# Scores on the 55 rows and maxima on the 54 stacked rows of their head, in two halves of the array's rows

## The chip, the cores and the metric

The kernel runs as one program on the 8 cores of a Trainium2 chip. Each core has TensorE (PE in the profile, its weight loads PEld), VectorE (DVE), ScalarE (ACT), GpSimd (POOL) and SyncE (SP), which issues transfers. The metric is the device time of the slowest core in microseconds. Before the change it is 1542.67 us, the median of 3 runs (1542.55 to 1545.51).

## The reference, cut to what matters

Four layers follow one another on `x` (2 batches of 1024 tokens, 288 channels, with a conditioning vector). Four cores share a batch; each does all its tokens up to layer 1 of attention and a quarter of them behind it. The first is a rotation. The other three, called layers 0, 1 and 2 of attention below, are each an attention with 16 heads of 18 channels and a feed-forward part.

```python
qkv = (h @ w_qkv + b_qkv).reshape(B, N, 3, nh, hd).transpose(2, 0, 3, 1, 4)
q, k, v = (qkv[0], qkv[1], qkv[2])
attn = jax.nn.softmax(jnp.einsum('bhqd,bhkd->bhqk', q, k) * hd ** (-0.5), axis=-1)
o = jnp.einsum('bhqk,bhkd->bhqd', attn, v).transpose(0, 2, 1, 3).reshape(B, N, C)
```

The second of the three (layer 1) also normalizes `q` and `k` per head. What is computed for each head is the product of queries and keys, the maximum of each query's row, the exponentials of the product less that maximum, and their weighting of the values. The kernel keeps the numbers in two parts, a high one that the array's fast float format holds and a low rest, and adds three products: high by high, low by high, high by low.

## The kernel before

**Tiling.** The function `attention` works through 4 units (n) of 4 heads. A unit in layers 0 and 1 has two halves of 512 queries, so there are 8 parts (g = 2n and 2n+1); in layer 2 each core owns 256 queries and there are 4 parts. A part has 8 steps, one for each tile of 128 keys. In a step TensorE computes the scores of the 4 heads for the next step (`scores`, L1180: pr 0 is heads 0 and 1, pr 1 heads 2 and 3, a PSUM bank for each head), then weights the values with the exponentials of this step (`weigh`, L1194), and between them it fills PSUM banks with other tasks (`fill`): projections of a later unit (`qk`, L1087), the values (`v`), and the maxima of the next part.

**The stacks.** The scores of a head need 54 rows: the 18 channels of the high queries, the low queries and the high queries again, against the high keys, the high keys and the low keys. A 55th row holds the negated maximum on the query side and ones on the key side. `qr` and `kr` hold them, heads 0 and 2 on rows 0 to 54, heads 1 and 3 on rows 64 to 118. The key stack has two heads in the same columns; the query stack has columns of its own for each head, zero on the other head's rows, so that a matmul over all 128 rows gives one head. GpSimd clears them (L861, L862). 24 transfers of SyncE fill the two stacks of a unit (`rows`, 12 for each, L769), after GpSimd has subtracted the low parts (L868, `stack_free`). In layer 2 GpSimd issues those of the keys. There are two pairs of stacks in layers 0 and 1 (unit n uses number n % 2), four in layer 2.

**The maxima.** A part needs for each of its 4 heads, 4 tiles of 128 queries and 2 halves of the keys a matmul of 512 columns and a VectorE maximum over it (L1155 and L1029, 32 in a part; in layer 2 half as many, L1149). They serve only as a shift of the exponent, so in layers 0 and 1 they are taken of the high queries and keys alone: `qz` holds the high queries of a half with zeros on the other heads' rows, four transfers fill it for each part (`alone`, L817), and it is multiplied by the unstacked high keys `kh`. In layer 2 they are taken of the stacks. When all 32 are there, VectorE joins the halves (L1042), TensorE turns the result (`turn`, L1158), VectorE negates it (L1033), and four transfers put it into row 55 of the query stack (`maxima`, L804).

**Order.** The class `Plan` writes one list of tasks for the opening and one for each step. TensorE, VectorE and ScalarE go through the same list in order, each doing its share. The maxima of part g begin 3 steps ahead of part g-1 and are spread over 8 steps, and the turn of part g-1 is the task just before the first maximum of part g. Tasks use three PSUM banks in turn. SyncE's queue in layers 0 and 1 is, for n = 1, 2, 3:

```python
alone(2 * n)
maxima(2 * n - 1)
rows(n)
alone(2 * n + 1)
maxima(2 * n)
```

Every engine works through its own queue in order, so whatever stands behind a waiting instruction waits too.

## Time and profile before

| what | us |
|---|---|
| median of the runs | 1542.67 |
| span of the profiled execution (slowest core, core 7) | 1538.1 |
| spans of the 8 cores | 1516.7 to 1538.1 |
| PE busy | 1293.9 (84%) |
| DVE busy | 892.4 (58%) |
| ACT busy | 666.6 (43%) |
| POOL busy | 290.2 (19%) |

The profile gives the span from the first to the last instruction; the runs' times hold in addition what lies around it. Durations below are from this one execution, on core 7. Its attention of layer 0 begins at 230.9 us and the projection behind it at 543.1; that of layer 1 lies from 880.5 to 1246.9, that of layer 2 from about 1357 to 1494.6. In rows of the timeline "x2" is two like instructions merged, with the time from the first one's start to the last one's end. A matmul's duration is longer than the time after which the next can start, so distances are read from start to start.

### The profile page before, as it was taken

The numbers are of one execution on the slowest core, as the hardware profiler recorded it, in microseconds if no ns is written. First come the engines' busy times: TensorE is split into PE (matmuls) and PEld (weight loads), VectorE is DVE, ScalarE is ACT, GpSimd is POOL, SyncE is SP. The second block draws the span as 40 slices with busy tenths as digits, with TensorE's granted clock in tenths as the row PEclk, the third lists the DMA queues.
The fourth block names the chain that finished last, engine by engine and source line by source line (L and its number), as shares of the span: only waits on it lengthen the run. The fifth ranks groups of instructions, "written<-read, shape, count | busy, mean of one in ns | idle before, by whom it ended". The sixth has DMA issues, their size and how long they took to land. (4 is left out here: it accounts for less than half of the span.)

```text
span 1538.1 us, 20284 instructions; the slowest of 8 cores (1516.7 to 1538.1 us)
## 1 busy us (share of the span) xinstructions
PE 1293.9 (84%) x7383; PEld 874.4 (57%) x7383; DVE 892.4 (58%) x2026; ACT 666.6 (43%) x1066; POOL 290.2 (19%) x246
## 2 busy tenths in 40 slices
PE   4778867899999977879899868999999956959895
PEld 1333436555555457778799755655555445956454
DVE  4777858576767253664633566565657345372624
ACT  2333315255556623222233343456565633344463
POOL 1001007000020022450500141101010021047313
PEclk9999968899999977877779888899999977989897
DMA  7212100111202033202000002020202031003120
GB/s 197 71 43 64 36 1 13 43 37 39 53 5 51 1 101 143 81 0 82 1 0 1 1 0 55 4 53 4 52 4 52 1 108 62 1 1 73 45 87 30
DMA packets 21434, 65.26 MB, mean 42 GB/s; under 512 B 6890, under 2 KB 10946, under 8 KB 19416
## 3 DMA queue, kind: packets, MB, share of 16 engines
q1 hardware_dynamic: 19032, 60.43, 13.8%
q0 software_dynamic: 2304, 3.54, 1.0%
q8 instruction: 59, 0.97, 0.3%
q14 instruction: 39, 0.32, 0.1%
HBM read 42.54 MB, written 0.33 MB: 28 GB/s over the span
## 5 line engine op out<-in xcount | busy, mean ns | idle before, releaser
L1029 DVE TENSOR_REDUCE a_stats<-a_psM 128x1 f32<-128x512 f32 x520 | 332.6, 684 | 131.2 <-PE a_psM L1155 114.4
L894 ACT ACTIVATE a_shared<-a_psS 128x1024 f32<-128x1024 f32 (+1 forms) x320 | 285.6, 937 | 209.6 <-PE a_psS L1180 208.9
L1180 PE MATMUL a_psS<-a_qr,a_kr 128*128 128x512 f32 (+1 forms) x640 | 191.7, 391 | 4.7 <-DMA a_qr<-a_mh 3.6
L1669 DVE TENSOR_TENSOR g_gl<-g_g,g_gh 128x512 fp32r<-128x512 f32 (+1 forms) x99 | 79.6, 805 | 197.8 <-ACT g_g L1637 197.6
L1155 PE MATMUL a_psM<-a_kh,a_qz 128*128 128x512 f32 x469 | 180.2, 429 | 8.2 <-ACT a_t L955 4.2
L1194 PE MATMUL a_psO<-a_shared,a_v 128*32 128x512 f32 (+1 forms) x1280 | 159.8, 572 | 1.0 <-ACT a_shared L894 1.0
L1155 PEld LDWEIGHTS a_psM<-a_kh,a_qz 128*128 128x128 f32 x469 | 82.7, 190 | 114.4 <-DVE a_stats L1029 85.5
L1180 PEld LDWEIGHTS a_psS<-a_qr,a_kr 128*128 128x128 f32 x640 | 115.2, 194 | 47.6 <-ACT a_shared L894 19.4
L1636 ACT ACTIVATE g_gh<-g_psU,f_b1e 128x512 fp32r<-128x512 f32 (+1 forms) x63 | 41.5, 659 | 127.8 <-PE g_psU L1698 127.7
L1713 PE MATMUL g_psA<-f_W2H,g_gh 128*128 128x288 f32 x234 | 73.1, 313 | 14.6 <-DVE g_gl L1669 7.7
L449 PE MATMUL r_psR<-r_A,r_sel 128*128 128x288 f32 (+42 forms) x128 | 43.9, 425 | 46.3 <-DVE r_A L355 39.0
L278 ACT ACTIVATE r_scr<-r_psR 64x288 f32<-64x288 f32 (+31 forms) x64 | 24.4, 382 | 119.4 <-PE r_psR L449 119.4
L1713 PE MATMUL g_psA<-f_W2L,g_gh 128*128 128x288 f32 x234 | 72.5, 310 | 0.0
L1713 PE MATMUL g_psA<-f_W2H,g_gl 128*128 128x288 f32 x234 | 72.5, 310 | 0.0
L458 PE MATMUL r_psZ<-r_wc,r_silu 96*1 96x387 f32 x144 | 57.8, 491 | 7.3 <-DMA r_bc<-in_b_cond 7.3
L1636 ACT ACTIVATE g_gh<-g_psU,g_b1e 128x512 fp32r<-128x512 f32 x36 | 24.8, 689 | 89.6 <-PE g_psU L1698 89.6
L1451 PE MATMUL p_ps<-early_wp,room 128*128 128x288 f32 x144 | 48.3, 504 | 12.2 <-DVE early_wp L1369 8.8
L1713 PEld LDWEIGHTS g_psA<-f_W2H,g_gh 128*128 128x128 f32 x234 | 47.8, 204 | 18.7 <-DVE g_gl L1669 9.1
L1376 POOL TENSOR_TENSOR f_W1L<-f_raw,f_W1H 128x2304 fp32r<-128x2304 f32 x3 | 15.8, 5257 | 210.4 <-ACT f_W L1475 210.4
L1194 PEld LDWEIGHTS a_psO<-a_shared,a_v 128*32 128x32 f32 x1280 | 25.6, 109 | 51.3 <-issue 39.1
L1698 PE MATMUL g_psU<-f_XH,f_W1H 128*128 128x512 f32 (+1 forms) x126 | 42.6, 424 | 13.8 <-ACTq L1626 13.8
L1713 PE MATMUL g_psA<-g_W2H,g_gh 128*128 128x288 f32 x144 | 45.0, 312 | 9.7 <-DVE g_gl L1669 9.7
(323 smaller groups left out, 2543.8 us busy)
## 6 DMA issues: line engine op xcount, KB each, us to landing
r_wc<-in_w_cond SPq DMA_DIRECT2D x8, 1306.1 KB
f_raw<-in_w SPq DMA_DIRECT2D x5, 1728.0 KB, 9.3
f_raw<-in_w SPq DMA_DIRECT2D x6, 1296.0 KB, 12.0
room<-in_wqkv SPq DMA_DIRECT2D x3, 2304.0 KB, 10.4
a_qr<-a_qh SPq DMA_DIRECT2D x64, 72.0 KB
a_kr<-a_kh SPq DMA_DIRECT2D x64, 72.0 KB
a_qz<-a_qh SPq DMA_DIRECT2D x64, 36.0 KB
a_qr<-a_ql SPq DMA_DIRECT2D x32, 72.0 KB
```

Source lines behind the costliest of these rows:

```text
L449: pe.matmul(psR[:, s:W], sel[:, :], A[:, s:W], start=True, stop=True).then_inc(row, 1)
L458: r = pe.matmul(psZ[0:NB, (p + c) % 2, 0:CC], silu[:, f, :], wc[:, p, f, c * CC:(c + 1) * CC], start=(f == 0), stop=(f == 2))
L894: act.activation(probs[kt % 2][:, 2 * pr:2 * pr + 2, :], psS[:, 2 * pr:2 * pr + 2, 0:QW], ACT.Exp, scale=SCALE).then_inc(ex, 1)
L1029: r = dve.tensor_reduce(mx[:, e // CPB, e % CPB:e % CPB + 1], ps, AX, ALU.max)
L1155: r = pe.matmul(ps, qz[:, h, t * P:(t + 1) * P], kh[unit % 2][:, keys], start=True, stop=True)
L1180: r = pe.matmul(psS[:, h, 0:QW], kr[n % STACKS][:, h // 2, kt * P:(kt + 1) * P], qr[n % STACKS][:, h, half * QW:(half + 1) * QW], start=Tr ...
L1194: r = pe.matmul(psO[HP * h:HP * (h + 1), 0:QW], v[:, kt, n * P + HP * h:n * P + HP * (h + 1)], probs[kt % 2][:, h, :], start=(kt == 0), st ...
L1451: r = pe.matmul(ps[:, n % 4, 0:C], o, wpg[:, q, :], start=(q == 0), stop=(q == QUADS - 1))
L1636: act.activation(gh[:, g % GS, :], psU[:, g % GS, 0:ch], func, bias=bias)
L1669: dve.tensor_tensor(gl[:, g % GS, :], g32[:, g % GS, :], gh[:, g % GS, :].bitcast(F32), ALU.subtract).then_inc(glow, 1)
L1698: r = pe.matmul(psU[:, g % GS, 0:ch], lhs, rhs, start=(a == 0), stop=(a == len(terms) - 1))
L1713: r = pe.matmul(psA[:, t, 0:C], lhs[:, h % GS, cols], rhs[e % 2][:, kt, :], start=(kt == 0 and a == 0), stop=(kt == KT - 1 and a == 2))
```

## The change

The query stack gets the layout of the key stack: two heads in the same columns, one on rows 0 to 54 and one on rows 64 to 118. A score matmul names only the 55 rows of its head, so that a head uses one half of the array's rows. The maxima of all layers are taken of the stacks, on their first 54 rows, and run through the heads 0, 1, 2, 3 in turn instead of all tiles of a head first. Gone are the zero-padded copy `qz` with its transfers and its clearing, and the clearing of the query stacks. The high queries have two buffers. `Plan` is as before, so every task stands where it stood. In SyncE's queue the calls of `alone` are taken out and the rest keeps its order.

```diff
--- before.py
+++ after.py
@@ -652,6 +652,7 @@
     MROW = 3 * HD
+    rows_of = lambda h, n: slice(64 * (h % 2), 64 * (h % 2) + n)
     f = lambda ap: ap.bitcast(F32)
@@ -676,12 +677,11 @@
         t32 = None if norm else sb("t32", [P, SLOTS, CH])
-        qh = [sb(f"qh{i}", [P, queries], F32R) for i in range(STAGE)]
+        qh = [sb(f"qh{i}", [P, queries], F32R) for i in range(2)]
         ql = [sb(f"ql{i}", [P, queries], F32R) for i in range(STAGE)]
...
         kl = [sb(f"kl{i}", [P, SEQ], F32R) for i in range(STAGE)]
-        qz = None if few else sb("qz", [P, 4, QW], F32R)
-        qr = [sb(f"qr{i}", [P, 4, queries], F32R) for i in range(STACKS)]
+        qr = [sb(f"qr{i}", [P, 2, queries], F32R) for i in range(STACKS)]
         kr = [sb(f"kr{i}", [P, 2, SEQ], F32R) for i in range(STACKS)]
@@ -705,12 +705,11 @@
             sem(n) for n in ("small", "w_hi", "w_lo", "wv_lo", "stat", "mv", "std", "rstd", "xn"))
-        filled, dve_served, act_served, comb, hi_ok, lo_ok, zeros_ok, ones_ok, one_ok, sc, ex, pv, u_ok, dev_ok = (
-            sem(n) for n in ("filled", "dve_served", "act_served", "comb", "hi", "lo", "zeros", "ones", "one", "sc", "ex", "pv", "u", "dev"))
+        filled, dve_served, act_served, comb, hi_ok, lo_ok, ones_ok, one_ok, sc, ex, pv, u_ok, dev_ok = (
+            sem(n) for n in ("filled", "dve_served", "act_served", "comb", "hi", "lo", "ones", "one", "sc", "ex", "pv", "u", "dev"))
         qr_in = [sem(f"qr_in{i}") for i in range(STACKS)]
...
         m_in = [sem(f"m_in{i}") for i in range(STACKS * HALVES)]
-        z_in = [sem(f"z_in{h}") for h in range(4)]
         block = ph.enter_context(nc.Block())
@@ -718,11 +717,16 @@
+        def max_tile(e):
+
+            pair, h = divmod(e, 4)
+            return h, pair // CPB, pair % CPB
+
         def staged(n, j, high):
...
             if kind == "q":
-                t = (qh if high else ql)[n % STAGE]
+                t = qh[n % 2] if high else ql[n % STAGE]
             else:
@@ -759,23 +763,23 @@
             else:
-                eng.wait_ge(ones_ok, 2 * (n + 1))
-
-        def stack_rows(eng, n, stacks, per_head, blocks, done):
+                eng.wait_ge(ones_ok, n + 1)
+
+        def stack_rows(eng, n, stacks, blocks, done):
...
                     at = 64 * (h % 2) + HD * a
-                    eng.dma_start(f(stacks[n % STACKS][at:at + HD, h // (2 // per_head), :]), f(src[HP * h:HP * h + HD, :])).then_inc(
+                    eng.dma_start(f(stacks[n % STACKS][at:at + HD, h // 2, :]), f(src[HP * h:HP * h + HD, :])).then_inc(
                         done[n % STACKS], 16)
...
         def stack_queries(eng, n):
-            hi, lo = qh[n % STAGE], ql[n % STAGE]
-            stack_rows(eng, n, qr, 2, (hi, lo, hi), qr_in)
+            hi, lo = qh[n % 2], ql[n % STAGE]
+            stack_rows(eng, n, qr, (hi, lo, hi), qr_in)
...
             hi, lo = kh[n % 2], kl[n % STAGE]
-            stack_rows(eng, n, kr, 1, (hi, hi, lo), kr_in)
+            stack_rows(eng, n, kr, (hi, hi, lo), kr_in)
@@ -801,20 +805,8 @@
                     row = 64 * (h % 2) + MROW
-                    sp.dma_start(f(qr[n % STACKS][row:row + 1, h, half * QW:(half + 1) * QW]).rearrange("o (t c) -> o t c", c=P),
+                    sp.dma_start(f(qr[n % STACKS][row:row + 1, h // 2, half * QW:(half + 1) * QW]).rearrange("o (t c) -> o t c", c=P),
                                  f(mh[h * TPW:(h + 1) * TPW, :])).then_inc(m_in[g % (STACKS * HALVES)], 16)
-
-            def alone(g):
-
-                n, half = divmod(g, HALVES)
-                if g == 0:
-                    sp.wait_ge(zeros_ok, 1)
-                wait_high(sp, n, half)
-                for h in range(4):
-                    if g:
-                        after(sp, "max", g - 1, (h + 1) * CPB * TPW - 1)
-                    head = slice(HP * h, HP * h + HD)
-                    sp.dma_start(f(qz[head, h, :]), f(qh[0][head, half * QW:(half + 1) * QW])).then_inc(z_in[h], 16)
@@ -836,15 +828,11 @@
             else:
-                alone(0)
                 rows(0)
-                alone(1)
                 maxima(0)
                 for n in range(1, QUADS):
-                    alone(2 * n)
                     maxima(2 * n - 1)
                     rows(n)
-                    alone(2 * n + 1)
                     maxima(2 * n)
@@ -852,13 +840,10 @@
         def _(pool):
-            if not few:
-                pool.memset(f(qz[:, :, :]), 0.0).then_inc(zeros_ok, 1)
             low_weights(pool, w_lo, 0)
...
                 for i in (range(STACKS) if n == 0 else ()) if norm else range(n, min(n + 1, STACKS)):
-                    pool.memset(f(qr[i][:, :, :]), 0.0).then_inc(ones_ok, 1)
                     pool.memset(f(kr[i][:, :, :]), 1.0).then_inc(ones_ok, 1)
@@ -904,12 +889,7 @@
                 kind, c, w = TILES_QK[j]
-                if kind == "q" and n >= STAGE:
-                    if not few:
-                        for h in range(4):
-                            act.wait_ge(z_in[h], 16 * ((n - 1) * HALVES + c + 1))
-                    wait_stacked(act, n - STAGE)
-                elif n >= 2:
+                if n >= 2:
                     wait_stacked(act, n - 2)
@@ -1026,7 +1006,8 @@
                         dve.wait_ge(comb, n)
-                    r = dve.tensor_reduce(mx[:, e // CPB, e % CPB:e % CPB + 1], ps, AX, ALU.max)
+                    h, t, c = max_tile(e)
+                    r = dve.tensor_reduce(mx[:, h * TPW + t, c:c + 1], ps, AX, ALU.max)
                 elif kind == "turn":
@@ -1046,7 +1027,7 @@
                 if norm:
-                    dve.wait_ge(ones_ok, 4)
+                    dve.wait_ge(ones_ok, 2)
                 dve.memset(f(bv), 0.0).then_inc(one_ok, 1)
@@ -1141,18 +1122,12 @@
                     unit, half = divmod(n, HALVES)
-                    h, t, c = e // (CPB * TPW), e // CPB % TPW, e % CPB
+                    h, t, c = max_tile(e)
                     tokens, keys = slice(half * QW + t * P, half * QW + (t + 1) * P), slice(c * CH, (c + 1) * CH)
-                    if few:
-                        if e == 0:
-                            wait_stacked(pe, unit)
-                        r = pe.matmul(ps, qr[unit][:, h, tokens], kr[unit][:, h // 2, keys], start=True, stop=True)
-                    else:
-                        if e == 0:
-                            wait_high(pe, unit, NT - 1)
-                        if t == 0 and c == 0:
-                            pe.wait_ge(z_in[h], 16 * (n + 1))
-                        r = pe.matmul(ps, qz[:, h, t * P:(t + 1) * P], kh[unit % 2][:, keys], start=True, stop=True)
+                    if e == 0:
+                        wait_stacked(pe, unit)
+                    rows, i = rows_of(h, MROW), unit % STACKS
+                    r = pe.matmul(ps, qr[i][rows, h // 2, tokens], kr[i][rows, h // 2, keys], start=True, stop=True)
                 elif kind == "turn":
@@ -1177,8 +1152,9 @@
                         after(pe, *plan.bank_user[plan.opened[RING + h]])
-                    r = pe.matmul(psS[:, h, 0:QW], kr[n % STACKS][:, h // 2, kt * P:(kt + 1) * P],
-                                  qr[n % STACKS][:, h, half * QW:(half + 1) * QW], start=True, stop=True)
+                    rows = rows_of(h, MROW + 1)
+                    r = pe.matmul(psS[:, h, 0:QW], kr[n % STACKS][rows, h // 2, kt * P:(kt + 1) * P],
+                                  qr[n % STACKS][rows, h // 2, half * QW:(half + 1) * QW], start=True, stop=True)
                 r.then_inc(sc, 1)
...
             def weigh(at):

```

TensorE's queue in layer 0, about the turn of part 1 (L1158 before, L1133 after). Numbers behind names are buffers: `a0_kr1` and `a0_qr1` are the stacks of unit 1. Semaphores are shown by the number's first user: `r_sent1` and `r_w_in1` are here the counts of transfers into the stacks of unit 1, `r_dve_done` counts VectorE's tasks. Before:

```order
L1155 MATMUL a0_psM<-a0_kh0,a0_qz 128x512 [waits r_dve_done]
L1158 MATMUL a0_psM<-ident,a0_top 16x128 [waits r_nd,r_dve_done]
L1180 MATMUL a0_psS<-a0_qr0,a0_kr0 128x512 [waits r_c_got]
L1180 MATMUL a0_psS<-a0_qr0,a0_kr0 128x512
L1155 MATMUL a0_psM<-a0_kh1,a0_qz 128x512 [waits a0_z_in0,r_x_out,r_dve_done]
L1180 MATMUL a0_psS<-a0_qr0,a0_kr0 128x512 [waits r_c_got]
L1180 MATMUL a0_psS<-a0_qr0,a0_kr0 128x512
```

And after the change:

```order
L1130 MATMUL a0_psM<-a0_kr0,a0_qr0 128x512 [waits r_dve_done]
L1133 MATMUL a0_psM<-ident,a0_top 16x128 [waits r_nd,r_dve_done]
L1156 MATMUL a0_psS<-a0_qr0,a0_kr0 128x512 [waits r_c_mm]
L1156 MATMUL a0_psS<-a0_qr0,a0_kr0 128x512
L1130 MATMUL a0_psM<-a0_kr1,a0_qr1 128x512 [waits r_sent1,r_w_in1,r_dve_done]
L1156 MATMUL a0_psS<-a0_qr0,a0_kr0 128x512 [waits r_c_mm]
L1156 MATMUL a0_psS<-a0_qr0,a0_kr0 128x512
```

No task moved. The first maximum of part 2 waited for a transfer into the padded copy, and now waits for those into both stacks of unit 1.

SyncE's queue in layer 0, from the transfers of the maxima of part 0 to the first of the stacks of unit 1. Before (L817 is the padded copy of part 2):

```order
L804 DMA a_qr<-a_mh 1x4x128 x4
L817 DMA a_qz<-a_qh 18x512 x4
L804 DMA a_qr<-a_mh 1x4x128 x4
L769 DMA a_qr<-a_qh 18x1024
L769 DMA a_qr<-a_ql 18x1024
```

And after the change:

```order
L808 DMA a_qr<-a_mh 1x4x128 x8
L773 DMA a_qr<-a_qh 18x1024
L773 DMA a_qr<-a_ql 18x1024
```

The copy of part 2 is gone from the queue. The stacks of unit 1 stand where they stood, behind the transfers of the maxima of part 1.

## Rows read from the trace of the kernel before

**Rows 1.** The page's costliest groups: line, engine, names, count | busy, mean | idle before.

```profile
L1029 DVE TENSOR_REDUCE a_stats<-a_psM 128x1 f32<-128x512 f32 x520 | 332.6, 684 | 131.2 <-PE a_psM L1155 114.4
...
L1180 PE MATMUL a_psS<-a_qr,a_kr 128*128 128x512 f32 (+1 forms) x640 | 191.7, 391 | 4.7 <-DMA a_qr<-a_mh 3.6
```

**Rows 2.** Busy times in a window: window, PE, PEld, DVE, ACT, POOL, clock, DMA.

```profile
475.00:500.00 25.00, 23.92 (x154) 12.84 (x146) 19.48 (x34) 15.12 (x17) 0.00 (x0) 1.00 0.10 25
```

**Rows 3.** Timeline, one step of layer 0: start, duration, engine, line, names, count.

```profile
400.69 1.06 PE L1194 MATMUL a_psO<-a_shared,a_v 128*32 128x512 f32 x8
...
401.68 0.73 PE L1155 MATMUL a_psM<-a_kh,a_qz 128*128 128x512 f32 x2
...
402.22 2.48 DVE L1029 TENSOR_REDUCE a_stats<-a_psM 128x1 f32<-128x512 f32 x4 [0.56 <-PE a_psM L1155]
402.25 0.63 PE L1180 MATMUL a_psS<-a_qr,a_kr 128*128 128x512 f32 x2
...
402.72 0.39 PE L1155 MATMUL a_psM<-a_kh,a_qz 128*128 128x512 f32 x1
...
402.92 1.94 ACT L894 ACTIVATE a_shared<-a_psS 128x1024 f32<-128x1024 f32 x2 [0.50 <-PE a_psS L1180]
...
403.73 1.06 PE L1194 MATMUL a_psO<-a_shared,a_v 128*32 128x512 f32 x8
```

**Rows 4.** Timeline, layer 0, the turn of part 1 and SyncE's queue after it.

```profile
328.69 0.27 PE L1158 MATMUL a_psM<-ident,a_top 128*16 128x128 f32 x1 [1.08 <-DVE a_top L1042]
...
329.26 0.40 PE L1155 MATMUL a_psM<-a_kh,a_qz 128*128 128x512 f32 x1
...
329.31 2.49 SPq L804 DMA_DIRECT2D a_qr<-a_mh  x4
331.90 0.77 SPq L769 DMA_DIRECT2D a_qr<-a_qh  x1
...
349.04 0.70 SPq L769 DMA_DIRECT2D a_kr<-a_kl  x1
...
357.09 2.49 SPq L804 DMA_DIRECT2D a_qr<-a_mh  x4
...
393.41 2.48 SPq L804 DMA_DIRECT2D a_qr<-a_mh  x4
```

**Rows 5.** Timeline of PE, a matmul of 33 rows between full ones.

```profile
266.91 0.39 PE L1087 MATMUL a_psM<-a_W,a_X 128*128 128x512 f32 x1
267.23 0.50 PE L1132 MATMUL a_psM<-a_bv,a_one 33*128 33x512 f32 x1
267.65 0.73 PE L1155 MATMUL a_psS<-a_kh,a_qz 128*128 128x512 f32 x2
```

**Rows 6.** Timeline, layer 2, transfers of the first maxima and the first scores.

```profile
1422.61 3.20 SPq L804 DMA_DIRECT2D a_qr<-a_mh  x4
...
1427.12 1.19 PE L1180 MATMUL a_psS<-a_qr,a_kr 128*128 128x256 f32 x4 [3.61 <-DMA a_qr<-a_mh]
```

**Rows 7.** Timeline, openings: first maximum and last stacking command of layers 0, 1.

```profile
263.43 1.16 PE L1155 MATMUL a_psS<-a_kh,a_qz 128*128 128x512 f32 x4 [1.40 <-ACT a_t L955]
...
282.23 0.70 SPq L769 DMA_DIRECT2D a_kr<-a_kl  x1
...
936.57 0.47 PE L1155 MATMUL a_psS<-a_kh,a_qz 128*128 128x512 f32 x1 [3.34 <-ACT a_sq L955]
...
954.92 0.70 SPq L769 DMA_DIRECT2D a_kr<-a_kl  x1
```

**Rows 8.** Busy times in windows of the opening of layer 0, as rows 2.

```profile
282.00:284.00 2.00, 0.00 (x0) 0.00 (x0) 2.00 (x5) 0.00 (x0) 0.00 (x0) 1.00 0.42 102
...
294.00:296.00 2.00, 2.00 (x6) 1.54 (x5) 0.00 (x0) 0.41 (x1) 0.00 (x0) 0.52 0.00 0
```

**Rows 9.** Timeline, opening of layer 0: VectorE's normalization and GpSimd's clearing.

```profile
240.78 0.94 DVE L995 TENSOR_SCALAR a_v<-x,a_mv,a_rstd 128x288 f32<-128x288 f32 x1
...
242.96 3.56 POOL L861 MEMSET a_qr<- 128x4096 f32 x1
...
243.27 3.41 DVE L995 TENSOR_SCALAR a_v<-x,a_mv,a_rstd 128x288 f32<-128x288 f32 x1
```

## The prediction

> **What bounds the kernel now.** I read the page first, then the busy times by windows of 25 us, then the timeline of one step of an attention, of its SyncE queue and of the openings. The work that the change touches sits in three attentions: layer 0 from about 230 to 542 us, layer 1 from 880 to 1240, layer 2 from 1357 to 1493. In the page the reader is to see that VectorE's maxima cost 684 ns each and wait mostly for the matmul that feeds them, and that the score matmuls wait for almost nothing [rows 1]. In the steady stretch PE is busy 23.92 of 25 us at full clock, DVE 19.48, ACT 15.12 [rows 2]: TensorE bounds the steps, VectorE is next.
>
> One step (from one weighting of the values to the next) runs from 400.69 to 403.73, 3.04 us [rows 3]. In it are eight matmuls of 512 columns, four scores and four maxima, which follow one another at 0.235 us (402.25 to 402.72 for two), and the weighting, which holds PE for 0.99 us (400.69 to 401.68). DVE takes four maxima in 2.48 us, ACT two exponentials in 1.94 [rows 3]. Eight such steps make a part: from the maxima command at 329.31 to that at 357.09 is 27.8 us, to 393.41 another 36.3, since four projections are in it [rows 4].
>
> **The change, part by part.**
>
> *Pairs in the array.* A matmul on rows 0 to 54 and the next on rows 64 to 118 can run beside each other. No row of before shows this for rows; what it shows is that four matmuls into four groups of 32 columns do so: eight of the weighting's, 512 columns each, are through in 0.99 us [rows 3]. So the bounds of a pair are 0.235 us (full) and 0.47 (none). I take 0.235, the row nearest in kind. By the new order a step is score pair, one maximum, score pair, one maximum, weighting, two maxima. The single maximum behind a pair delays the next pair, the other joins no partner; I count 5 places of 0.235 for the 8 of before, 0.705 us a step, 5.6 a part of 8 steps.
> The projections and the sums stay on all rows, so the array changes its division more often. A 33-row matmul between full ones shows the price: 266.91 to 267.65 is 0.74 us for two places of 0.235, 0.27 for going there and back [rows 5]. One pair of such changes in a plain part, five in one with projections.
> A plain part then needs on PE 27.8 - 5.6 + 0.3 = 22.5 us; DVE needs 19.48/25 x 27.8 = 21.7. With two engines so near each other and three banks between them I take 24.0, so 3.8 saved; a part with projections saves 5.6 - 1.35 = 4.3. In layer 0: first part 4, four plain 15.2, two with projections 8.6, the last (no maxima left, ACT's 1.94 a step is near) 1.5, sum 29. In layer 1, where four parts carry extra work, 4 + 4 x 4.3 + 2 x 3.8 + 1.5 = 30. Layer 2 has 32 steps of half the width, which wait more for transfers; at most 64 x 0.12 (scores) + 32 x 0.235 (maxima) = 15, I take 5. Together -64. Bounds: 0, and 112 x 0.705 + 16 x 0.47 + 15 = 102.
> The Trainium skill, TensorE: Matmul & The Clock Gate, section Packing small matmuls, states that different row groups run at once and gives 3.07 times for four of them. By that efficiency, an estimate, a pair would take about 0.3 us, the gain would be some 20 us less and the sum about 1680.
>
> *The maxima wait for the stacks.* This is the large term. Before, the maxima of part 2n read the zero-padded copy, whose four transfers stand on SyncE's queue ahead of everything of that unit. Now the first of them waits for all 24 stacking transfers of unit n, and on SyncE these stand behind the four transfers of the maxima of part 2n-1, which wait for the turn (transpose and negation) of that part. On TensorE the first maximum of part 2n stands right behind that turn, with one score pair between. So nothing can hide them. Before: turn at 328.69, first maximum of part 2 at 329.26, the four transfers at 329.31, stacking from 331.90, its last command at 349.04 for 0.70 [rows 4]. From its last command to use I take 2.0 us, from the maxima's transfers in layer 2: four in 3.20 from 1422.61, the scores go at 1427.12, 1.3 behind the end [rows 6]; the stacks are larger. PE then waits from 329.3 to 349.74 + 2.0 = 351.7, 22.4 us. Behind the waiting matmul stand all scores, the weighting and the projections, so ACT and DVE stop too, and nothing makes it up. It happens for n = 1, 2, 3 in layers 0 and 1, six times: +134. Bounds: 19.3 each (28 commands of 0.69 alone) and 25, so 116 and 150.
>
> *The first unit.* In the openings the same wait has no turn ahead: the first maximum began at 263.43 and at 936.57; the last stacking command was at 282.23 and 954.92 [rows 7]. With 0.70 + 2.0 it can now begin at 284.9 and 957.6: +21.5 and +21.0, together +42 (36 to 44). DVE then runs its 32 maxima as before. Layer 2's maxima already read the stacks: 0.
>
> *The clock.* After a wait PE ran at 1.2 GHz: without any work from 282 to 284, at a clock of 1.00, it then worked without a gap and still shows 0.52 at 294 to 296 [rows 8]. After each of the eight waits the first steps run so. Something like 7 us of steps at 4.3 us (double PE work) instead of 2.7 loses 2.5 us; six times, and 1 for each opening, where DVE sets the pace: +17. Bounds 0 and 40 (5 us each).
>
> *The memsets.* POOL loses the clearing of the padded copy and of the query stacks. Beside them DVE's normalization stretches: 3.41 us beside a memset of 3.56 instead of the 0.94 of one just before [rows 9], and that chain feeds the opening. There is one such place in layer 0 and there are two in layer 1. Each gives back 2.5 to 3; with the padded copy's memset, which comes first of all, layer 0 gains 3.8, layer 1 6.5, layer 2 with its quarter-size stacks 1.5; together -12. Bounds 0 and -17. The 64 transfers of the copy leave SyncE's queue; behind them stood only the maxima's transfers, for which TensorE didn't wait in layers 0 and 1: 0. The second buffer of the high queries spares ScalarE a wait for the stacks of the unit before, which land some 20 us ahead of its next projection (349.74 against the part that begins at 357.09): 0.
>
> **Sum.** The profiled span is 1538.1 us and the median of the runs 1542.67, so 4.6 lie around the span; I add them and work from 1542.7. 1542.7 + 134 + 42 + 17 - 64 - 12 = 1660. Ends of all terms together: 1542.7 + 116 + 36 - 102 - 17 = 1576, and 1542.7 + 150 + 44 + 40 + 12 (changes of division) = 1789.
>
> **Rivals.**
> *No pairing*: matmuls in the two halves follow one another as before. For it: no row shows row halves together; against: the column groups. The 64 us are gone: 1724. Chance 0.12.
> *A clock that stays low*: with pairs PE is busy for less of each step, and it falls to 1.2 GHz inside the steps too, not just behind the waits. For it: 2 us without work were enough to be followed by the low clock [rows 8]; against: in the steps PE never stops so long [rows 3]. A quarter of the 112 steps at 4.3 instead of 3.0 us costs 36, with pauses between some 30: 1690. Chance 0.15.
> *More of the pairing comes through*: PE and DVE interlock without loss, a plain part takes 22.5 and the pauses restart warm: gain 90 instead of 64, 10 less for the clock: 1624. Chance 0.1.
> *Not slower*: the waits turn out short, because the 28 commands of SyncE follow one another faster when they don't share the stretch with a working PE. The eight waits together cost 176 of a net +117, so each must shrink from 22 to 7 us, 28 commands in about 5 us, 0.2 each: that is the point. Against it: the 23 intervals from 331.90 to 349.04 are 0.745 each, and one command alone takes 0.70 [rows 4, 7], whatever PE does. Time then 1540. Chance 0.02.
> The forecast itself, with its own spread from the bounds of wait and gain, has 0.61: 1635 to 1685. The range over the cases, leaving out the far ends: 1612 to 1712.
>
> The bound between same and different is 0.2%, 3 us, what a measurement of this kernel can tell. Only the last rival reaches it or passes it: faster 0.01, same 0.01, slower 0.98.
>
> **What would show it.** Right: six stretches of about 22 us in layers 0 and 1 in which PE, DVE and ACT have nothing and SyncE issues stacking transfers, each ended by a transfer into a stack; first maxima near 281 and 951 (the waits less what the memsets give); steps of about 2.7 us; DVE no longer stretched to 3.41. Wrong: maxima of an even part that start within a few us of the turn; pairs whose second matmul starts 0.235 behind the first; steps still at 3.04; a clock of 0.5 in the middle of a part.

## The result, and the profile after

The changed kernel takes 1712.6 us, median of 5 runs (1700.40 to 1781.87); the two longest are disturbed and left out of the comparison: 1.1078 times the time of before, 95% interval 1.0998 to 1.1158. It is slower by 10.8%, some 166 us, where 1660 (plus 117) was forecast. The profiled execution has a span of 1698.7 us against 1538.1, plus 160.6. Its slowest core is core 1; the times of the views below are of core 7 where they say so, which was also the core read of before. After the change the maxima stand in L1130 and L1010 (L1155 and L1029 before), the scores in L1156, the weighting in L1170, the transfers in L773 and L808.

From the page of the kernel after (columns as in [rows 1]):

```profile
span 1698.7 us, 20118 instructions; the slowest of 8 cores (1669.3 to 1698.7 us)
PE 1272.5 (75%) x7383; PEld 809.1 (48%) x7383; DVE 885.0 (52%) x2026; ACT 665.7 (39%) x1066; POOL 268.3 (16%) x236
L1010 DVE TENSOR_REDUCE a_stats<-a_psM 128x1 f32<-128x512 f32 x520 | 330.2, 683 | 260.2 <-PE a_psM L1130 247.2
L1130 PE MATMUL a_psM<-a_kr,a_qr 54*128 54x512 f32 x520 | 201.8, 511 | 146.6 <-DMA a_kr<-a_kl 133.0
L1156 PE MATMUL a_psS<-a_qr,a_kr 55*128 55x512 f32 (+1 forms) x640 | 159.4, 446 | 8.4 <-ACT a_shared L879 3.8
L1130 PE MATMUL a_psS<-a_kr,a_qr 54*128 54x512 f32 x56 | 19.9, 524 | 48.2 <-DMA a_kr<-a_kl 47.6
```

A maximum costs VectorE what it did [rows 1], but TensorE now stands 133.0 us in front of the maxima inside the layers and 47.6 in front of those of the openings, each time for the last transfer into the key stack. The first is the term 134 of the prediction. The second holds the 42 and the idle time that the first maxima of before had too, 1.40 and 3.34 us [rows 7]: 47.6 less these is 42.9. Here is one of the six places, in the timeline of core 7 (start, length, engine and line, idle time before it and what ended it); it answers to [rows 4]:

```profile
346.57 0.27 PE L1133 MATMUL a_psM<-ident,a_top 128*16 128x128 f32 x1 [1.08 <-DVE a_top L1023]
346.77 0.50 PE L1156 MATMUL a_psS<-a_qr,a_kr 55*128 55x512 f32 x2
...
347.18 2.42 SPq L808 DMA_DIRECT2D a_qr<-a_mh  x4
349.71 0.77 SPq L773 DMA_DIRECT2D a_qr<-a_qh  x1
...
366.85 0.70 SPq L773 DMA_DIRECT2D a_kr<-a_kl  x1
369.52 0.76 PE L1130 MATMUL a_psM<-a_kr,a_qr 54*128 54x512 f32 x1 [22.25 <-DMA a_kr<-a_kl]
```

In order these are the turn, one pair of scores, the four transfers of the maxima, 24 stacking transfers 0.74 apart, and, 2.0 us behind the end of the last command, the first maximum. TensorE had nothing to do for 22.25 us.

The next rows are stretches of core 7 (columns as in [rows 2]; the number behind the five busy times is the granted clock, 1.00 being 2.4 GHz). They are the first part of layer 0, a part with a pause, one with projections, a plain one, then the pause itself, what follows it, and a piece of the projection part:

```profile
302.20:346.60 44.40, 40.26 (x158) 21.06 (x158) 20.61 (x34) 20.52 (x25) 5.10 (x4) 0.84 0.00 1
346.60:395.90 49.30, 25.45 (x170) 10.98 (x170) 21.41 (x36) 16.22 (x17) 0.00 (x0) 0.72 0.15 36
395.90:432.60 36.70, 33.45 (x197) 16.17 (x198) 21.84 (x36) 21.08 (x25) 5.13 (x4) 0.91 0.08 22
566.40:591.20 24.80, 23.26 (x169) 9.87 (x170) 21.41 (x36) 16.11 (x17) 0.00 (x0) 1.00 0.01 2
347.00:369.00 22.00, 0.26 (x2) 0.00 (x0) 0.15 (x1) 1.02 (x1) 0.00 (x0) 0.51 0.32 81
370.00:375.00 5.00, 5.00 (x21) 1.98 (x18) 3.14 (x6) 1.84 (x2) 0.00 (x0) 0.51 0.00 0
410.00:414.00 4.00, 4.00 (x14) 2.77 (x12) 1.89 (x3) 1.13 (x2) 0.00 (x0) 0.50 0.00 0
```

The parts of before, in the same order, took 43.9, 27.8, 36.3 and 27.8 us:

```profile
284.80:328.70 43.90, 41.54 (x158) 24.47 (x159) 20.60 (x34) 20.61 (x25) 5.13 (x4) 0.88 0.02 6
328.70:356.50 27.80, 26.72 (x170) 14.49 (x171) 21.54 (x36) 16.11 (x17) 0.00 (x0) 1.00 0.28 70
356.50:392.80 36.30, 33.35 (x198) 19.71 (x199) 22.10 (x36) 21.07 (x25) 5.15 (x4) 1.00 0.09 26
484.70:512.50 27.80, 26.72 (x169) 14.46 (x170) 21.54 (x36) 16.10 (x17) 0.00 (x0) 1.00 0.01 3
```

The pause part lost 21.5 and the plain part gained 3.0, about as forecast. The first part and the part with projections were to gain 4 and 4.3 and gained nothing on this core (the medians are further below). In both the clock is lower than before: at 410 to 414 it is half (1.2 GHz), in the middle of a part, 40 us behind the last pause.

A plain step of the changed kernel at the full clock, TensorE and VectorE of core 7:

```profile
571.41 0.50 PE L1130 MATMUL a_psM<-a_kr,a_qr 54*128 54x512 f32 x2
571.75 0.40 PE L1156 MATMUL a_psS<-a_qr,a_kr 55*128 55x512 f32 x2
571.95 2.49 DVE L1010 TENSOR_REDUCE a_stats<-a_psM 128x1 f32<-128x512 f32 x4 [0.21 <-PE a_psM L1130]
571.99 0.39 PE L1130 MATMUL a_psM<-a_kr,a_qr 54*128 54x512 f32 x1
571.99 0.61 PE L1156 MATMUL a_psS<-a_qr,a_kr 55*128 55x512 f32 x2
572.69 0.50 PE L1130 MATMUL a_psM<-a_kr,a_qr 54*128 54x512 f32 x1
573.12 1.06 PE L1170 MATMUL a_psO<-a_shared,a_v 128*32 128x512 f32 x8
```

Matmuls on different halves do run side by side: a maximum and a score both start at 571.99, and the two scores of 571.75 hold TensorE for 0.24 us together. The eight matmuls take 5 places (starts one behind another): two maxima, two scores, a maximum with a score, a score, a maximum. The prediction counted 5 as well, but grouped them otherwise. The step is 2.70 us, where before had 3.04.

### The profile page after: what moved, and what is told of

Its sections match the earlier page's. It is cut to its first block and busy times, and to the rows that moved or that the text cites. A ratio compares the mean times of both kernels' runs of the same rounds, so it can differ in the third digit from the quotient of the medians.

```text
span 1698.7 us, 20118 instructions; the slowest of 8 cores (1669.3 to 1698.7 us)
## 1 busy us (share of the span) xinstructions
PE 1272.5 (75%) x7383; PEld 809.1 (48%) x7383; DVE 885.0 (52%) x2026; ACT 665.7 (39%) x1066; POOL 268.3 (16%) x236
## 5 line engine op out<-in xcount | busy, mean ns | idle before, releaser
L1010 DVE TENSOR_REDUCE a_stats<-a_psM 128x1 f32<-128x512 f32 x520 | 330.2, 683 | 260.2 <-PE a_psM L1130 247.2
L1130 PE MATMUL a_psM<-a_kr,a_qr 54*128 54x512 f32 x520 | 201.8, 511 | 146.6 <-DMA a_kr<-a_kl 133.0
L1130 PEld LDWEIGHTS a_psM<-a_kr,a_qr 54*128 54x128 f32 x520 | 85.4, 207 | 299.6 <-issue 149.4
L1645 DVE TENSOR_TENSOR g_gl<-g_g,g_gh 128x512 fp32r<-128x512 f32 (+1 forms) x99 | 89.3, 906 | 194.4 <-ACT g_g L1613 194.3
L1170 PE MATMUL a_psO<-a_shared,a_v 128*32 128x512 f32 (+1 forms) x1280 | 173.2, 616 | 0.9 <-ACT a_shared L879 0.9
L1156 PE MATMUL a_psS<-a_qr,a_kr 55*128 55x512 f32 (+1 forms) x640 | 159.4, 446 | 8.4 <-ACT a_shared L879 3.8
L1156 PEld LDWEIGHTS a_psS<-a_qr,a_kr 55*128 55x128 f32 x640 | 88.8, 214 | 43.0 <-ACT a_shared L879 24.1
L449 PE MATMUL r_psR<-r_A,r_sel 128*128 128x288 f32 (+42 forms) x128 | 43.9, 425 | 45.5 <-DVE r_A L355 38.3
L1010 DVE TENSOR_REDUCE a_stats<-a_psS 128x1 f32<-128x512 f32 x56 | 35.4, 679 | 74.1 <-PE a_psS L1130 48.3
L1612 ACT ACTIVATE g_gh<-g_psU,g_b1e 128x512 fp32r<-128x512 f32 x36 | 24.8, 689 | 89.4 <-PE g_psU L1674 89.4
L1130 PE MATMUL a_psS<-a_kr,a_qr 54*128 54x512 f32 x56 | 19.9, 524 | 48.2 <-DMA a_kr<-a_kl 47.6
L853 POOL TENSOR_TENSOR a_ql<-a_sq,a_qh 128x512 fp32r<-128x512 f32 x8 | 10.1, 1276 | 282.9 <-ACT a_sq L935 282.9
```

Source lines behind the costliest of these rows:

```text
L449: pe.matmul(psR[:, s:W], sel[:, :], A[:, s:W], start=True, stop=True).then_inc(row, 1)
L1010: r = dve.tensor_reduce(mx[:, h * TPW + t, c:c + 1], ps, AX, ALU.max)
L1130: r = pe.matmul(ps, qr[i][rows, h // 2, tokens], kr[i][rows, h // 2, keys], start=True, stop=True)
L1156: r = pe.matmul(psS[:, h, 0:QW], kr[n % STACKS][rows, h // 2, kt * P:(kt + 1) * P], qr[n % STACKS][rows, h // 2, half * QW:(half + 1) * QW ...
L1170: r = pe.matmul(psO[HP * h:HP * (h + 1), 0:QW], v[:, kt, n * P + HP * h:n * P + HP * (h + 1)], probs[kt % 2][:, h, :], start=(kt == 0), st ...
L1612: act.activation(gh[:, g % GS, :], psU[:, g % GS, 0:ch], func, bias=bias)
```

## The experiments

The numbers by part below are medians over the eight cores of one profiled execution. A change of division is a change, from one matmul to the next, between all 128 rows of the array and one half of them. "Layer 0", "layer 1" and "layer 2" are the time from the first turn of an attention to its last weighting. For before they are 248.9, 269.9 and 68.4 us, for after 311.0, 336.6 and 63.3.

### The wait alone

```diff
 (in before, layers 0 and 1)
                         if e == 0:
-                            wait_high(pe, unit, NT - 1)
+                            wait_stacked(pe, unit)
```

> The kernel before with one edit: the first maximum of a unit waits for the unit's stacked rows (as after), nothing else. Theory A (the time of the change is six pauses in the middle and two later openings, and the halves take something back): a pause part of after is 49.3 us where a plain part of after is 24.8, so a pause costs 24.5; six are 147, the two openings 21.5 + 21.0 and a clock restart of 1 each, sum about +191, so 1734 us, above the changed kernel's 1700. Steps stay at 3.04 us. Rival B (the halves bring nothing by themselves, so that the wait alone is all of the difference): +158 to +162, so about 1703. Rival C (most of the loss is not the wait but the two matmuls of a pair sharing something): under 1650.

Measured 1.1261 (1.1207 to 1.1315) times before, some 194 us more, against 191 expected; steps stay at 3.04. Layers 0 and 1 take 322.8 and 346.4, layer 2 68.4 as before. So the wait costs more than the whole change, and all that the halves and the dropped memsets give back is about 28 us (by the two intervals, 13 to 43). Theory A held, B and C fell. The parts of this kernel, core 7, in the same order as above:

```profile
307.30:348.00 40.70, 38.44 (x157) 22.50 (x158) 20.61 (x34) 20.61 (x25) 5.16 (x4) 0.96 0.02 4
348.00:400.30 52.30, 28.89 (x169) 15.11 (x170) 21.55 (x36) 16.22 (x17) 0.00 (x0) 0.77 0.15 37
400.30:436.70 36.40, 33.44 (x199) 19.79 (x199) 22.10 (x36) 21.08 (x25) 5.16 (x4) 1.00 0.12 26
578.10:605.80 27.70, 26.66 (x169) 14.39 (x169) 21.55 (x36) 16.11 (x17) 0.00 (x0) 1.00 0.01 3
```

Against this kernel the changed one gains 3.0 in the pause part and 2.9 in the plain part, nothing on this core in the projection part (0.7 by the cores' median), and loses 3.7 in the first. The clock of the projection part is 1.00 here, although a pause of the same length stands ahead of it. The pauses are not why it falls there.

### Stacks begun earlier and on two queues

```diff
 (in after)
                 for n in range(1, QUADS):
-                    maxima(2 * n - 1)
-                    rows(n)
+                    rows(n)            # the queries' 12 alone
+                    maxima(2 * n - 1)
 (GpSimd, all layers; in layer 1 the keys of unit 1 wait for the last task "v" of unit 0)
-                if few:
-                    stack_free(pool, n)
-                    stack_keys(pool, n)
+                stack_free(pool, n)
+                stack_keys(pool, n)
```

> The changed kernel, with the stack transfers of the keys issued from GpSimd's queue in all layers (12 of 24), and the 12 of the queries on SP's queue ahead of the maxima of part 2n-1 instead of behind them. Theory A (a pause is the issue of 24 transfers one behind another, 0.75 us each, begun only behind the turn): both queues start when the low parts are done (339.1, 429.6, 514.0 in layer 0, where the turns were at 346.6, 432.6, 517.0; 5 to 9 us ahead of the turn in layer 1), and end 9 us later. Pauses shrink from 22 to 2 to 9 us, openings get 9 us shorter each: about 106 + 18 off, so 1580 (1565 to 1610). Rival B (the transfers are bound by the DMA engines or the memory, not by the queue that issues them, so two queues take as long as one): only the earlier start helps, 3 to 9 us a pause, about 1660.

Measured 1.0504 (1.0476 to 1.0532), 1615 us: some 90 us better than after, but 35 short of theory A. The six pauses shrink from 22 us to 10 on average, in layer 0 to 8.2, 12.2 and 12.2. The timeline of core 7 at the second pause:

```profile
411.05 2.67 SPq L773 DMA_DIRECT2D a_qr<-a_qh  x2
411.21 0.99 POOL L773 DMA_DIRECT2D a_kr<-a_kh  x2
...
413.76 2.30 SPq L773 DMA_DIRECT2D a_qr<-a_ql  x1
414.14 0.99 POOL L773 DMA_DIRECT2D a_kr<-a_kh  x2
415.12 0.50 POOL L773 DMA_DIRECT2D a_kr<-a_kl  x1
416.11 3.96 SPq L773 DMA_DIRECT2D a_qr<-a_qh  x2
420.11 0.70 SPq L773 DMA_DIRECT2D a_qr<-a_ql  x1
...
425.71 0.76 PE L1129 MATMUL a_psM<-a_kr,a_qr 54*128 54x512 f32 x1 [12.22 <-DMA a_qr<-a_qh]
```

GpSimd issues its twelve in 0.50 us each and ends at 415.6, but beside them most of SyncE's commands take 1.3 to 2.3 us instead of 0.70, and so do the two behind them (3.96 us from 416.11). So theory A's 9 us for twelve became 14.3 (409.45 to 423.78), and now the queries come last. From the first command to the first maximum the 24 take 16.3 us, where one queue took 19.8: the second queue gives 3.5 us a pause, and the rest of the gain comes from starting ahead of the turn and of the maxima's transfers. The pause is a matter of when and how the transfers are issued; where the delay of SyncE's commands arises the trace doesn't show.

### No neighbours in different halves

```diff
 (in after)
-    rows_of = lambda h, n: slice(64 * (h % 2), 64 * (h % 2) + n)
+    rows_of = lambda h, n: slice(64 * (h // 2), 64 * (h // 2) + n)
 (stacks, transfers and the row of maxima likewise; column block h % 2)
-            pair, h = divmod(e, 4)
+            h, pair = divmod(e, CPB * TPW)
```

> The changed kernel, with heads 0 and 1 in the lower half of the rows and heads 2 and 3 in the upper one, and the maxima head by head: scores and maxima still on 55 and 54 rows, but neighbours lie in the same half. Theory A (a pair in two halves runs side by side, and that makes a plain step 2.70 us instead of 3.04): steps go back to about 3.0, plain parts to 27.5, and the time is 1700 + 15 to 25, about 1720. Rival B (fewer rows, or the queue's fewer transfers, give the shorter step): steps stay at 2.70 and the time at 1700.

Measured 1.1629 (1.1578 to 1.168), 1806 us. Both theories fell: A on the step, B on the time. Steps at the full clock are 2.70 us as with pairs, and the plain part of core 1 takes 25.1. But layers 0, 1 and 2 take 338.4, 368.3 and 89.2, with a clock of 0.72 to 0.82 in the first two and 0.51 in the third. The step by the timeline of core 1:

```profile
597.45 0.73 PE L1130 MATMUL a_psM<-a_kr,a_qr 54*128 54x512 f32 x2
597.79 0.49 PEld L1156 LDWEIGHTS a_psS<-a_qr,a_kr 55*128 55x128 f32 x4
597.98 2.48 DVE L1010 TENSOR_REDUCE a_stats<-a_psM 128x1 f32<-128x512 f32 x4 [0.21 <-PE a_psM L1130]
```

VectorE works 2.48 of 2.70 us and waits 0.21 for the first maximum behind the weighting. It is the bound. Pairs are not wholly gone: where a maximum or a score stands next to one of the other half they still run together, so that by the starts 6 places of 0.235 are left, where after has 5. The last three experiments test this reading.

### Scores in halves, maxima on all rows, and the mirror of it

```diff
 (in before)
-                    r = pe.matmul(psS[:, h, 0:QW], kr[n % STACKS][:, h // 2, ...],
-                                  qr[n % STACKS][:, h, ...], start=True, stop=True)
+                    r = pe.matmul(psS[:, h, 0:QW], kr[n % STACKS][rows, h // 2, ...],
+                                  qr[n % STACKS][rows, h, ...], start=True, stop=True)
```

> The kernel before, with only the scores on 55 rows in two halves; the zero-padded copy, the maxima on 128 rows and their order are as before. Theory A (a step of 2.70 us is four maxima of VectorE at 0.68, which any six or fewer places of matmuls allow; and maxima on 128 rows keep the clock up): plain steps 2.70 us or near it, clock above 0.93 in layers 0 and 1; 14 parts save 1 to 3 us each, so 1515 (1500 to 1530), faster than before. Rival B (the order of the maxima or the stacks behind them made the step shorter, not the pairs of scores): steps 3.04, 1538. Rival C (55 rows of the scores are enough to bring the clock down): clock of layers 0 and 1 below 0.9 and 1550 or more.

Measured 1.0506 (1.0445 to 1.0567), 1612 us, and steps of 3.39 us at the full clock: longer than before's 3.04, although the two scores of a pair now run side by side. All three theories fell on the step, and C on the clock too, which is 0.89 to 0.98 in layers 0 and 1. Weight loads of core 1 in one step (PEld is the engine that loads them):

```profile
518.49 0.19 PEld L1182 LDWEIGHTS a_psS<-a_qr,a_kr 55*128 55x128 f32 x2 [0.37 <-issue]
518.92 0.19 PEld L1156 LDWEIGHTS a_psM<-a_kh,a_qz 128*128 128x128 f32 x1 [0.25 <-issue]
519.35 0.18 PEld L1182 LDWEIGHTS a_psS<-a_qr,a_kr 55*128 55x128 f32 x2 [0.25 <-issue]
519.79 0.19 PEld L1156 LDWEIGHTS a_psM<-a_kh,a_qz 128*128 128x128 f32 x1 [0.25 <-DVE a_stats L1030]
520.22 0.16 PEld L1196 LDWEIGHTS a_psO<-a_shared,a_v 128*32 128x32 f32 x8 [0.25 <-issue]
```

Wherever the rows change between 128 and a half, the loader stands idle for 0.25 us or more and the next matmul starts 0.43 behind the last instead of 0.235: each change costs 0.20 us, and there are four more of them in a step. In before and after, scores and maxima share one division and in a plain step such gaps stand only at the weighting. The Trainium skill, TensorEngine Tiling (Array Packing), section Tiling Modes, says that a change of the tiling mode drains TensorE, a change of tile alone doesn't; the trace agrees in what it shows, 0.20 us for each change of division and none between the two halves (571.75 to 571.99 above). To see the rule apart from the scores' rows I put the maxima in halves (on the padded copy, as in the kernel "everything on 64 rows" below) and the scores back on all rows:

```diff
 (in the kernel "everything on 64 rows")
-                    rows = rows_of(h, 64)
+                    rows = slice(0, P)
```

> The same kernel with its scores on all 128 rows again, so that only the maxima are in halves: a mirror of the one in which only the scores were. Theory A (each change between 128 rows and halves costs about 0.2 us, visible as 0.25 us of idle weight load with nothing to wait for, where two weight loads of one division overlap the matmul before): four changes a step again, plain steps 3.3 to 3.5 us although there are pairs, third layer slower than before's 68 us, and the time near 1600. Rival B (it was the scores' rows, not the changes): steps below 3.04, about 1520.

Measured 1.0665 (1.0632 to 1.0698), 1637 us, steps of 3.60 us. Theory A held in kind; its step was 0.1 to 0.3 too short.

### Maxima on 18 rows, without waits

```diff
 (in after, layers 0 and 1)
                     if e == 0:
-                        wait_stacked(pe, unit)
-                    rows, i = rows_of(h, MROW), unit % STACKS
-                    r = pe.matmul(ps, qr[i][rows, h // 2, tokens], kr[i][rows, h // 2, keys], ...)
+                        wait_high(pe, unit, NT - 1)
+                    rows, i = slice(HP * h, HP * h + HD), unit % 2
+                    r = pe.matmul(ps, qh[i][rows, tokens], kh[i][rows, keys], ...)
 (ScalarE, before it writes the projections of unit n, n >= 2)
                     wait_stacked(act, n - 2)
+                    if not few:
+                        after(act, "max", HALVES * (n - 1) - 1, NMX - 1)
```

> The changed kernel's scores on 55 rows in halves, but in layers 0 and 1 the maxima are taken of the unstacked high queries and keys, 18 rows of each head where they lie (from rows 0, 32, 64 and 96), so without a padded copy and without a wait for stacked rows. Seen so far: the grant of the clock goes with the rows that the matmuls use. In the third layer, where no pause differs, it is 0.90 to 0.95 on 128 rows (68 us), 0.68 to 0.84 on pairs of 54 and 55 rows (63 to 70 us), 0.51 on the same rows one after another (89 us). Theory A (that is so, and maxima of 18 rows count for less still): no pauses, openings some 4 to 6 us shorter, plain steps 2.70 us where the clock is full, but the clock of layers 0 and 1 falls to 0.8 or less, and a step at the low clock is 4.2 to 4.7 us: 1550 (1520 to 1600). Rival B (the clock falls only because of the pauses and the openings): clock 0.97 in layers 0 and 1 as in the kernel before, about 1500. Rival C (transfers late for the scores): stalls at the first scores of a part with the clock at 1.00 ahead of them.

Measured 1.1359 (1.1323 to 1.1395), 1746 us: slower than after, although TensorE never waits for a transfer in these layers. The clock of layers 0 and 1 is 0.60 to 0.67, steps at the low clock take 5.48 us (at the full clock 3.14). The whole of layer 0 on core 1, and below it its last stretch, in which there are no maxima, read:

```profile
286.60:644.60 358.00, 342.99 (x1392) 132.30 (x1392) 157.43 (x253) 150.26 (x164) 17.87 (x13) 0.65 0.07 18
622.20:644.60 22.40, 20.35 (x165) 7.02 (x165) 1.23 (x3) 19.35 (x21) 0.00 (x0) 1.00 0.00 1
```

Theory A had the direction but only a small part of the size (1550). This is the run that shows the clock to be a cost of its own: TensorE is busy for 343 of 358 us and still gets 0.65. The kernel with only its scores in halves also has several changes of division in a step and keeps 0.89 to 0.98 in layers 0 and 1, so in these layers such changes alone don't bring the clock down. The likeliest difference is that its maxima use 128 rows and these 18, but these stand in four groups of rows and in another order too, and no run separates that. In layer 2 that same kernel has 0.51 to 0.54.

### Scores on 64 rows

```diff
 (in after, with the query stacks cleared again)
-                    rows = rows_of(h, MROW + 1)
+                    rows = rows_of(h, 64)
```

> The changed kernel with its scores on 64 rows of a half instead of 55 (the nine added rows of the queries are zero, so two memsets of 3 us stand again in the opening of a layer). Same pauses, same pairs. Theory A (the clock goes with the rows used): it is higher than after's, 0.85 or more instead of 0.81 to 0.84 in layers 0 and 1 and 0.80 to 0.90 in the third, and the time 5 to 15 us less in spite of 4 us more in the openings: 1690 to 1700. Rival B (rows don't matter to the clock, what does is that matmuls stand two by two and end early): the clock as in after and 1703 to 1708.

Measured 1.1007 (1.0975 to 1.104), 1689 us. The intervals of this and of after overlap, so the gain isn't established; the clock of layers 0 and 1 is 0.81 to 0.85 as in after, that of layer 2 0.81 to 0.84 on every core, where in after it is 0.68 to 0.84. At most the nine rows take away some of the worst cases in layer 2. Open.

### Everything on 64 rows of a half, with the padded copy

```diff
 (in before; scores and layer 2's maxima on rows_of(h, 64) of the stacks)
+                odd, e = divmod(e, 2 * CPB * TPW)
+                pair, up = divmod(e, 2)
+                h = odd + 2 * up
...
-                        r = pe.matmul(ps, qz[:, h, t * P:(t + 1) * P], kh[unit % 2][:, keys], ...)
+                        rows = slice(64 * (h // 2), 64 * (h // 2) + 64)
+                        r = pe.matmul(ps, qz[rows, h, t * P:(t + 1) * P], kh[unit % 2][rows, keys], ...)
```

> The kernel before, with its zero-padded copy and its early maxima kept, but every score and every maximum on 64 rows of one half: scores of head h in half h mod 2 of the stacks, maxima of head h in half h div 2 of the copy, where its 18 rows and zeros lie, heads in the order 0, 2, 1, 3 so that neighbours lie in different halves. So pairs, one division of the array for scores and maxima, and no wait for stacked rows. Theory A (the step of 2.70 us comes from pairs and from scores and maxima sharing one division; what made the step 3.39 in the kernel with only its scores in halves is the change of division between them, four changes a step; the low clock came of the pauses, of short rows and of such changes): plain steps 2.70 us, no pauses, clock 0.95 or more in layers 0 and 1; parts save 3, 2 and 1 us as they do in the changed kernel: 1500 (1485 to 1525), faster than before. Rival B (the clock falls because pairs leave the array idle longer, whatever the rows): clock 0.85 to 0.9 in layers 0 and 1, 1540 to 1560.

Measured 0.9803 (0.9783 to 0.9823), 1506 us: faster than before by 2%, as theory A had it. The plain part is the same 24.80 us as in the changed kernel and there is no pause (core 1, a part of layer 0 and the whole of layer 2):

```profile
327.30:352.10 24.80, 23.23 (x170) 9.86 (x170) 21.41 (x36) 16.10 (x17) 0.00 (x0) 1.00 0.32 79
1381.30:1444.30 63.00, 53.98 (x493) 26.89 (x496) 34.16 (x61) 36.86 (x68) 14.94 (x20) 0.89 0.26 68
```

Layers 0, 1 and 2 take 237.0, 258.9 and 62.9 us, 11.9, 11.0 and 5.5 less than before. The clock of layers 0 and 1 is 0.91 to 0.98, not the 0.95 or more of theory A and still below before's 0.95 to 0.99: on several cores a plain part is 26.3 instead of 24.8. With 55 and 54 rows in the place of 64 where the data allow it, and so without the memsets of the query stacks:

> The same fastest kernel with 55 rows for the scores and 54 for the third layer's maxima in place of 64, which lets the memsets of the query stacks go, as in the changed kernel; the maxima of layers 0 and 1 stay on 64. Theory A (fewer rows bring the clock down a little, as they did between the changed kernel and its variant with 64 rows, 1700 against 1689; the memsets lie on no path here, since the first maximum waits for the copy and not for the stacks): 1506 plus 0 to 10. Rival B (rows between 55 and 64 don't matter, memsets do): 1498 to 1503.

Measured 0.9778 (0.9737 to 0.9819): the same within the intervals. Neither the memsets nor nine rows decide anything here.

### The same without pairs, and with a shorter VectorE

The fastest kernel with heads 0 and 1 in the lower half, 2 and 3 in the upper, maxima head by head (the edits of the kernel without neighbours above):

> The kernel that was fastest so far (everything on 64 rows of a half, no pause), with its neighbours put into the same half: heads 0 and 1 in the lower, 2 and 3 in the upper half, maxima head by head. Scores and maxima still share one division. Theory A (at the full clock a step is four maxima of VectorE and a wait of 0.21, 2.70 us, with pairs or without; what pairs buy is the clock: 64 rows used at a time bring it down as 54 did): full steps 2.70, clock 0.8 in layers 0 and 1 and 0.5 in the third, steps at the low clock 4.7 us, time 1600 (1570 to 1640). Rival B (the clock of the kernel on 54 rows without pairs fell for its pauses and its 54 rows): clock 0.93 as with pairs, 1510. Rival C (without pairs the step goes back to 3.04 at the full clock): 1545.

Measured 1.0075 (1.0046 to 1.0104), 1554 us. Layers 0, 1 and 2: 242.2, 266.6, 86.3. In layers 0 and 1 rival B holds: the clock is 0.90 to 0.97, and the pairs that this order takes away are worth 2 to 3%. In layer 2 theory A holds: the clock is 0.53 to 0.56 on six cores and 0.70 on two, and they are worth 23 us. Full steps are 2.70 again. Then both with VectorE relieved; the maximum leaves out half of the keys:

```diff
-                    r = dve.tensor_reduce(mx[:, h * TPW + t, c:c + 1], ps, AX, ALU.max)
+                    r = dve.tensor_reduce(mx[:, h * TPW + t, c:c + 1], ps[:, 0:256], AX, ALU.max)
```

> The fastest kernel (all in halves on 64 rows, pairs, no pause), in which VectorE takes each maximum over 256 of the 512 columns only; that leaves half of the keys out of the exponents' shift. TensorE's work is the same. Theory A (with pairs a plain step of 2.70 us is VectorE's: four maxima of 0.62 and a wait of 0.21 behind the weighting; TensorE needs less): a maximum costs about 0.38 us, and steps shrink to TensorE's own, 5 places of 0.235 and the weighting of 0.99 and two changes of division of 0.1 to 0.2, 2.3 to 2.5 us; plain parts 21 to 22.5 us instead of 24.8. Rival B (TensorE bounds the step at 2.70 also with pairs, by its changes of division): steps stay at 2.70.

> The same shortening of VectorE's maxima (half of the keys left out of the shift) in the kernel whose neighbours lie in the same half of the rows. Theory A (the pairs' gain was hidden behind VectorE): now it shows; with one or two places of 0.235 more in a step than with pairs, steps are 0.2 to 0.5 us longer than in the kernel with pairs and short maxima, 2.6 to 2.8. Rival B (pairs bring nothing at the full clock, whatever VectorE does): both kernels have the same steps.

Measured 0.959 (0.9557 to 0.9624) and 0.9882 (0.9841 to 0.9923), with steps of 2.43 and 2.58 us at the full clock, and plain parts of 22.9 and 24.2 (core 1, first the kernel with pairs, then the one without, both where the clock is 1.00):

```profile
377.40:400.30 22.90, 22.08 (x170) 10.04 (x170) 13.02 (x36) 16.01 (x17) 0.00 (x0) 1.00 0.33 82
```

```profile
377.60:401.80 24.20, 23.38 (x170) 11.43 (x170) 13.39 (x36) 16.01 (x17) 0.00 (x0) 1.00 0.33 80
```

Theory A held for both in kind: the steps do shrink, and the pairs' gain does show. Its sizes were a little off: the plain part is 22.9 and not 21 to 22.5, and pairs are worth 0.15 a step and not 0.2 to 0.5. TensorE's own step with pairs is 2.43 us, and VectorE's four maxima held it at 2.70.

## Why the prediction was right and where it missed

**Direction and main mechanism: right; the size, only just.** The forecast was 1660, and its range, 1612 to 1712, ends where the median lies; by the ratio the time is 1709. So the range held by luck: the sum was short by 49 us, of which the pairing makes 37 and the memsets 4.

**The waits: right in size.** Forecast 22.4 each, measured 22.2 (133.0 us for the six places), with the 2.0 us of landing that the prediction took, more than the 1.3 of [rows 6], for the larger stacks. With openings and clock restarts the sum was 193; the kernel with the wait alone shows about 194.

**Clock restarts: right.** Forecast 2.5 each. A pause part is 24.5 us longer than a plain part, 22.2 of it the pause, so 2.3 behind it. The clock is 0.51 at 370 to 375. One reading of [rows 8] was short: the 2 us without work from 282 to 284 are a piece of a wait of 3.39 us in before:

```profile
284.85 0.27 PE L1158 MATMUL a_psS<-ident,a_top 128*16 128x128 f32 x1 [3.39 <-DVE a_top L1042]
```

**The pairing: the term that was mis-sized.** Forecast -64, of it 29, 30 and 5 in layers 0, 1 and 2. Between the kernel with the wait alone and the changed one the three layers differ by 11.8, 9.8 and 5.1, together 27. What the array does with a pair was forecast rightly (0.24 us measured, 0.235 taken; the estimate of 0.3 was too long), and so was layer 2. Three steps of the working failed:

- *Plain parts*, 3.8 forecast, 3.0 measured. TensorE's 22.5 us was a good estimate (22.9 with VectorE relieved), but the allowance for TensorE and VectorE holding each other up was too small: VectorE's four maxima of 0.62 and its 0.21 us behind the weighting make 2.70 a step, 24.8 a part. The row was there: four maxima in 2.48 [rows 3]. The Trainium skill, TensorEngine Tiling (Array Packing), section Performance Considerations, states that tiling speeds up TensorE but not the evacuation of PSUM; it names a fourfold speedup as the case in which that may become the bottleneck. The trace agrees on the first and shows the bottleneck already with two halves: VectorE works 2.48 of the 2.70 us of a step.
- *Parts with projections*, 4.3 forecast, about 1 measured, and *first parts*, 4 forecast, 3.3 lost (medians over the cores 40.7 in before and with the wait alone, 44.0 after). I carried the plain part's gain over and took the clock for full outside the pauses. It isn't: the first part is at 0.84, the projection part at 0.91 on core 7 and 0.95 on others, where the kernel with the wait alone has 0.96 and 1.00. The stretch from the first turn to the first weighting shows it best. Wait alone, then after, core 7:

```profile
307.30:324.60 17.30, 16.77 (x60) 10.82 (x61) 4.80 (x9) 8.37 (x11) 2.57 (x2) 0.91 0.01 3
```

```profile
302.20:323.60 21.40, 20.26 (x56) 12.19 (x56) 4.90 (x9) 8.26 (x11) 2.54 (x2) 0.66 0.00 0
```

- *Layer 1* was forecast with the same 4 for its first part and 4.3 for each of four parts with extra work; 9.8 came of 30.

**The rival of a clock that stays low** was the nearest to what happened (1690), given 0.15. It was argued against with "in the steps PE never stops so long"; that was beside the point, because the clock fell in steps that TensorE filled. In the kernel with maxima on 18 rows it is 0.50 for whole parts without any pause.

**The memsets: right in layer 0, too large in layer 1.** From the start of the layer the first maximum moved by +18.1 (forecast 21.5 - 3.8 = 17.7) and by +18.2 (forecast 21.0 - 6.5 = 14.5). In layer 1 the normalization was no longer stretched to 3.41 (its longest are 1.7 beside the memsets left) and ended 4.8 us earlier, but the stack transfers began only 2.9 earlier. So a gain on VectorE's chain didn't pass in full to the transfers; what else they waited for wasn't followed up.

**The price of a change of division**, 0.27 there and back by [rows 5], was too low: it is 0.20 for each change, so 0.40. In the changed kernel there are few of them; the price decided the two kernels that have only their scores or only their maxima in halves.

## What to carry to other kernels

Before an early consumer is moved from an unstacked operand to a stacked one, find its place in the queue of whoever builds the stack: here that wait cost 194 us, and the better matmul form and the dropped memsets gave 28. Matmuls in halves of the rows pay when all their neighbours use the same division, when they alternate between the halves, and when the engine that empties PSUM keeps up; keep the padded copy for the early consumer and put it in the same halves, and the gain stands (-2%). And price the clock as a term of its own: between the kernels with maxima on 18 and on 64 rows, neither with a pause, it makes up most of 240 us (at the full clock their steps are 3.14 and 2.70 us, which over 112 steps is 49 us).
